# Directed graph convolution in 64x64 blocks instead of masked 128x128 products

## What was changed

`convolve` takes a pair of graphs. Each graph has two products with all 128 senders and 64 receivers (an upper and a lower column block), then two with 64 senders and 64 receivers. The second two of the odd graph use the other two quadrants of the array, for which VectorE writes masked blocks to the other half of the partitions (`moved_attn`, in `find_scales`, after the diagonals) and ScalarE copies the halves of two projections (`moved_values`). In the opening and in attention some VectorE operations change places.

```diff
+FIRST_NODES, SECOND_NODES = slice(0, SIDE), slice(SIDE, P)
...
+            moved_attn = e[:, GROUP - 1, :].rearrange("p (q n) -> p q n", q=PAIRS)
+            moved_values = (sb("moved_values", [P, FEATS], stack=one_kind), e.rearrange("p g n -> p (g n)")[:, 0:FEATS])
...
-            def convolve(t, g):
+            def convolve(t, pair):
+                even, odd = 2 * pair, 2 * pair + 1
                 pe.wait_ge(attnT_ready, t + 1)
-                pe.wait_ge(proj_ready, proj_nth(t, g, MATS - 1) + 1)
-                if g == GROUP - 1:
-                    pe.wait_ge(conv_ready, nth(t, 1))
-                into = conv_bank[g][:, 0:FEATS]
-                pe.matmul(into, attnT[:, 0, g, :], proj[:, g, 0, :], start=True, stop=False)
-                pe.matmul(into, attnT[:, 1, g, :], proj[:, g, 2, :], start=False, stop=True).then_inc(conv_in_psum, 1)
+                pe.wait_ge(proj_ready, proj_nth(t, odd, MATS - 1) + 1)
+                for g in (even, odd):
+                    if g == GROUP - 1:
+                        pe.wait_ge(conv_ready, nth(t, 1))
+                    for nodes, side in ((FIRST_NODES, 0), (SECOND_NODES, 1)):
+                        pe.matmul(conv_bank[g][nodes, 0:FEATS], attnT[:, side, g, nodes], proj[:, g, 2 * side, :],
+                                  start=True, stop=False)
+                for nodes, side in ((FIRST_NODES, 1), (SECOND_NODES, 0)):
+                    last = pe.matmul(conv_bank[even][nodes, 0:FEATS], attnT[nodes, side, even, nodes],
+                                     proj[nodes, even, 2 * side, :], start=False, stop=True)
+                last.then_inc(conv_in_psum, 1)
+                pe.wait_ge(moved_attn_ready, t + 1)
+                pe.wait_ge(moved_ready, nth(t, odd))
+                for nodes, senders in ((FIRST_NODES, SECOND_NODES), (SECOND_NODES, FIRST_NODES)):
+                    last = pe.matmul(conv_bank[odd][nodes, 0:FEATS], moved_attn[senders, pair, :],
+                                     moved_values[pair][senders, :], start=False, stop=True)
+                last.then_inc(conv_in_psum, 1)
...
                 convolve(t, 0)
-                convolve(t, 1)
                 if kind(t + 1) == "D":
                     project(t + 1, 0)
-                    convolve(t, 2)
-                    convolve(t, 3)
+                    convolve(t, 1)
...
+            def move_values(t, pair):
+                odd = 2 * pair + 1
+                act.wait_ge(proj_ready, proj_nth(t, odd, MATS - 1) + 1)
+                if pair:
+                    act.wait_ge(diag_done, nth(t, GROUP - 1))
+                for senders, home, side in ((FIRST_NODES, SECOND_NODES, 1), (SECOND_NODES, FIRST_NODES, 0)):
+                    act.activation(moved_values[pair][home, :], proj[senders, odd, 2 * side, :], ACT.Copy)\
+                       .then_inc(moved_ready, 1)
...
                 d_exponent(t)
+                if t:
+                    move_values(t, 0)
...
                 take_hT_high(t + 1, 1)
+                if t == 0:
+                    move_values(t, 0)
...
+                move_values(t, 1)
                 if kind(t + 1) == "D":
                     d_norm(t, 0)
...
                                              diag[t % HALVES][:, g:g + 1]).then_inc(diag_done, 1)
+                odd = dT_bank[:, :].rearrange("p (q b n) -> p q b n", q=PAIRS, b=2)[:, :, 1, :]
+                dve.wait_ge(diag_done, nth(t, GROUP - 1))
+                for senders, home, mask in ((FIRST_NODES, SECOND_NODES, lower_t), (SECOND_NODES, FIRST_NODES, upper_t)):
+                    last = dve.tensor_tensor(moved_attn[home, :, :], odd[senders, :, senders],
+                                             mask[senders, senders].unsqueeze(1).to_broadcast([SIDE, PAIRS, SIDE]), ALU.mult)
+                last.then_inc(moved_attn_ready, 1)
                 dve.scalar_tensor_tensor(denom[:, :], exp_sum[:, :], 1e-10, delta_sum[:, :], ALU.mult, ALU.add)\
                    .then_inc(d_denom_done, 1)
...
                         take_head_scores(v + SETS)
+                    take_probsT(v)
                     for n, what in FILLS_AFTER.get(v - 1, ()):
                         if what[0] == "V":
                             take_late_value(n, int(what[1]))
-                    take_probsT(v)
+                    if v % SETS == 0 and v:
+                        finish((v // SETS - 1) // GROUP, (v // SETS - 1) % GROUP)
                     if v % SETS == 0 and v + SETS < UNITS:
                         take_head_scores(v + SETS + 1)
-                    if v % SETS == 0 and v:
-                        finish((v // SETS - 1) // GROUP, (v // SETS - 1) % GROUP)
...
+            take_hT_low(0, 1)
             split_first_low(0)
-            take_hT_low(0, 1)
```

More of the change, by code:

```diff
@@ L162, in build @@
         v_bias, qk_bias = sb("v_bias", [P, FEATS]), sb("qk_bias", [P, 2, CHUNKS])
-        minus_q_bias, edge, minus_edge = sb("minus_q_bias", [P, CHUNKS]), sb("edge", [P, 1]), sb("minus_edge", [P, 1])
+        minus_q_bias, edges = sb("minus_q_bias", [P, CHUNKS]), sb("edges", [P, 2])
+        edge, minus_edge = edges[:, 0:1], edges[:, 1:2]
         head_value = sb("head_value", [P, HALVES, GROUP, HEADS, WIDE])
@@ L225, in build @@
             sem("d_delta_done"), sem("diag_done"), sem("d_denom_done"), sem("d_r_done"), sem("d_r2_done"), sem("minus_r_done"))
+        moved_ready, moved_attn_ready = sem("moved_ready"), sem("moved_attn_ready")
         d_dT_in_psum, attnT_ready, conv_in_psum, conv_ready = (
```

## What the kernel has to compute

```python
h = relu(layernorm(x))
a = softmax(h @ h.T / sqrt(384)) * adj
attn = a / (a.sum(-1) + 1e-10)
ctx = (attn * upper) @ (h @ Wl.T + bl) + diag(attn) * (h @ Ws.T + bs) + (attn * lower) @ (h @ Wr.T + br)
h = relu(layernorm(ctx) * gamma + beta)      # x = x + h where the layer ends
```

## Baseline

| | |
|---|---|
| time, median of 3 runs (us) | 363.01 (362.95 to 363.24) |
| profiled execution's own time / its span (us) | 363.11 / 361.3 |
| TensorE busy | 97% |
| VectorE busy | 82% |
| ScalarE busy | 45% |
| GpSimd busy | 33% |
| chain that ended last | TensorE 94%, ScalarE 2%, VectorE 1% |
| of it, lines 442 and 443 (`convolve`) | 4% + 4% |
| granted TensorE clock, mean | 0.995 |

### Profiler output for the unedited kernel

The page is one execution under the profiler, slowest core; times in us unless marked ns, Lnnn a source line. Parts: engine busy times, 40 slices in busy tenths (PEclk is TensorE's granted clock), DMA queues, the critical chain, the costliest instruction groups (busy, mean ns, idle before and its releaser), DMA issues.

```text
span 361.3 us, 7842 instructions; the slowest of 8 cores (359.8 to 361.3 us)
## 1 busy us (share of the span) xinstructions
PE 350.1 (97%) x2912; PEld 307.8 (85%) x2912; DVE 297.4 (82%) x978; ACT 162.0 (45%) x361; POOL 120.1 (33%) x203
## 2 busy tenths in 40 slices
PE   7999999999999999999999999999999999999975
PEld 6998898898898898899789789789789789778864
DVE  4889899899978868899868699799689997547984
ACT  3443344244251242235356531525431737967891
POOL 3200870773580672790591000000000218111221
PEclk9999999999999999999999999999999999999998
DMA  7999830100201300210010003200000000000101
GB/s 176 287 254 277 171 133 19 49 0 2 66 2 29 104 1 14 73 46 2 2 52 16 0 1 112 87 2 0 2 0 0 3 0 2 1 25 26 45 26 69
DMA packets 9621, 19.63 MB, mean 54 GB/s; under 512 B 1648, under 2 KB 6640, under 8 KB 9456
## 3 DMA queue, kind: packets, MB, share of 16 engines
q1 hardware_dynamic: 9584, 19.14, 18.8%
HBM read 17.57 MB, written 1.57 MB: 53 GB/s over the span
## 4 chain that ended last, share of the span: by engine, by line
PE 94%; ACT 2%; DVE 1%; issue 1%; POOL 0%; POOLq 0%; DVEq 0%
PE bank L120 23%; PE bank L122 22%; PE bank L121 22%; PE bank L366 4%; PE bank L442 4%; PE bank L443 4%; PE bank L563 3%; PE bank L411 2%; PE bank L654 2%; PE bank L647 2%; PE bank L630 2%; PE bank L447 1%; PE bank L433 1%; ACT scores L864 1%; PE bank L426 1%
## 5 line engine op out<-in xcount | busy, mean ns | idle before, releaser
L120 PE MATMUL bank<-weights_high,hT 128*128 128x384 f32 x285 | 100.1, 351 | 0.0
L121 PE MATMUL bank<-weights_low,hT 128*128 128x384 f32 x285 | 95.7, 336 | 1.7 <-issue 1.7
L122 PE MATMUL bank<-weights_high,hT 128*128 128x384 f32 x285 | 96.2, 338 | 0.0
L122 PEld LDWEIGHTS bank<-weights_high,hT 128*128 128x128 f32 x285 | 53.6, 188 | 1.9 <-issue 1.9
L120 PEld LDWEIGHTS bank<-weights_high,hT 128*128 128x128 f32 x285 | 53.7, 189 | 1.1
L121 PEld LDWEIGHTS bank<-weights_low,hT 128*128 128x128 f32 x285 | 53.8, 189 | 0.9
L973 DVE TENSOR_TENSOR proj<-bank,directed_bias 128x384 f32<-128x384 f32 x72 | 38.9, 552 | 9.9 <-PE bank L122 9.6
L120 PE MATMUL bank<-hT,weights_high 128*128 128x512 f32 x108 | 44.2, 410 | 0.5 <-ACT qkT L839 0.3
L122 PE MATMUL bank<-hT,weights_low 128*128 128x512 f32 x108 | 42.1, 390 | 0.0
L121 PE MATMUL bank<-hT,weights_high 128*128 128x512 f32 x108 | 42.1, 390 | 0.0
L747 ACT ACTIVATE h<-h,shift,rstd 128x384 f32<-128x384 f32 x24 | 17.0, 707 | 46.9 <-POOL shift L1401 46.9
(11 more groups left out here) (131 smaller groups left out, 712.3 us busy)
## 6 DMA issues: line engine op xcount, KB each, us to landing
raw_weights<-in_weights SPq DMA_DIRECT2D x17, 576.0 KB, 5.5
out<-features SPq DMA_DIRECT2D x8, 192.0 KB, 2.0
directed_bias<-in_directed_bias SPq DMA_DIRECT2D x1, 1152.0 KB, 19.9
features<-in_x SPq DMA_DIRECT2D x4, 192.0 KB, 3.7
features<-in_x SPq DMA_DIRECT2D x1, 768.0 KB, 13.8
raw_weights<-in_weights SPq DMA_DIRECT2D x3, 192.0 KB, 5.4
directed_bias<-in_directed_bias SPq DMA_DIRECT2D x3, 192.0 KB, 8.6
directed_gamma<-in_directed_gamma SPq DMA_DIRECT2D x1, 576.0 KB, 10.3
```

What stands on the lines that cost most here:

```text
L120: pe.matmul(out, left[0], right[0], start=start, stop=False)
L121: pe.matmul(out, left[0], right[1], start=False, stop=False)
L122: return pe.matmul(out, left[1], right[0], start=False, stop=stop)
```

## Timing with the edit

New time over old: 1.037, so slower.

The changed kernel takes 376.45 us (median of 4 runs, 376.16 to 377.52) against 363.04 (362.95 to 363.24): ratio 1.037, 95% interval 1.0351 to 1.039, or 13.4 us slower. The forecast was 364.8 with a range up to 368.5: the direction was right, the size was not. Two executions further down ran slow, with one die at a lower clock (388 us of the kernel before, 407 us of the one with early blocks); the ratios leave them out, the medians don't.

A forecast was written before the change was run, and what follows sets the result against it. TensorE was taken to bound the directed steps; +4.8 (wait) - 3.2 (smaller blocks) + 0.7 (added masks) - 0.5 (new order) = +1.8 us, giving 364.8 us, range 359.5 to 368.5.

The forecast's parts named there:

- TensorE bounds these steps: Directed steps: TensorE's chain ended last (94%) and never idles ahead of a convolution.
- the new wait outweighs the saving: Directed steps: +4.8 us of wait against 3.2 us saved; chances 0.57 slower, 0.31 faster, 0.12 within 0.2%.
- The wait was named: First pair's last quadrants wait for VectorE's masked block: 1.4, 2.6, 1.1 us late in steps 1 to 3; 4.8 us counted.
- Masks and last quadrants: First pair, after the last diagonal reduction: two small masks 0.5 us (estimated), then the last quadrants 0.65 us.
- gain a little on the stalled TensorE: Directed steps: VectorE doesn't slow with the stalled TensorE, so 4.8 of 5.1 us of lateness were counted.
- The added work: VectorE's added masks, where it is already busy over 90%, cost some 0.7 us more.
- The saving of smaller blocks: Convolution of two graphs: 2.25 us a pair instead of 2.58, taken as 0.35 saved, 4.2 us over twelve pairs.
- every pair that was not late by the wait: Convolution: the first pair loses three saves to the wait, leaving 9 x 0.35 = 3.2 us saved.
- The gain of VectorE's new order in the opening and in attention: Opening and attention: VectorE's new order may return 0.5 us.

The follow-up runs named there:

- with two abreast: Changed kernel without moved blocks: the odd graph's last two products take the even graph's quadrants, with no added masks, copies or waits; 372.42 us, ratio 1.0218.

## Review

### Why the prediction was right in direction and wrong in size

**The main cause.** TensorE waits in program order, with twelve of the sixteen passes of a pair of graphs done, for two small masked blocks that VectorE makes at the end of its backlog. Making the same blocks earlier in VectorE's order, with the same operations, shortened the directed steps from 155.6 to 147.0 us (143.6 before the change) and the kernel from 376.45 to 368.18. The wait, with the lowered clock behind it, is 8.6 of the 12.0 us lost in these steps; 1.5 of the 8.6 are the clock.

**That TensorE bounds these steps, and that the new wait outweighs the saving: right.** TensorE had no wait there before, so each new one went into the time. The direction came out for the reason given; the size failed because every term of the sum was too favourable to the change.

**The wait was named, and put at 4.8 us; it is 7.1 without the clock** (154.1 us of directed steps with the clock kept full, 147.0 with the blocks made early). The forecast had the first pair of graphs late by 1.4, 2.6 and 1.1 us in steps 1 to 3, and in time in steps 0, 4 and 5. Measured over the stretch from the last issue before the pair to the second issue after it, 2.93 us before, it was 4.87, 6.56 and 4.50 on a core with full clock: 1.9, 3.6 and 1.6 late, and 0.3 in step 4; in step 5 it was 0.7 late (4.15 against 3.41). Two terms were too small. Masks and last quadrants were put at 1.15 us after the diagonals; in step 2 they took 1.4 (94.83 to 96.27), the masks 0.6 of it instead of the 0.5 estimated. And VectorE came later, where the forecast had it gain a little on the stalled TensorE: its diagonals of step 2 ended 4.0 us after the pair began, and 4.6 after the change.

**The added work was put at 0.7 us and cost 3.9.** With the added masks and copies kept and the old products put back, the directed steps took 147.5 us against 143.6, of which 1.5 is one wait at the last graph of step 5. The forecast charged it for VectorE being over 90% busy, but the busy share doesn't tell the cost: step 1, where VectorE was 94% busy before, lost nothing, step 2, at 85%, lost 1.2 us. In step 2 TensorE waits for a projection that VectorE moves out behind the masks, and in step 5 for a bank that VectorE has not emptied. That ScalarE's copies have a part is not excluded.

**The saving of smaller blocks was put at 0.35 us a pair and is 0.14 to 0.18.** The passes themselves came out as forecast (2.24 us a pair against 2.25), but TensorE pays at the border: the first block pass issues 0.27 us after the last whole-array product, and the second product behind the pair 0.28 after the first, where whole products of a projection follow one another at 0.17. The Trainium skill, TensorEngine Tiling (Array Packing), Key Properties, says that changing the tiling mode drains TensorE; the trace agrees with these 0.1 us at either end. And the forecast counted the saving for every pair that was not late by the wait, 3.2 us; over all six steps some 0.5 remain.

**The lowered clock was not foreseen.** After the 2.9 us wait of step 2 seven of eight cores show the clock at half and took 1.6 to 2.9 us longer for the directed steps than the eighth, which kept it. With the wait filled by products that nobody reads, the clock stayed full on all cores and these steps took 154.1 instead of 155.6 us. Why one core kept its clock stays open.

**The gain of VectorE's new order in the opening and in attention was put at 0.5 us; none is seen.** The opening ends at 31.85 instead of 31.7 us, and the part behind the directed steps takes 186.0 instead of 185.4.

The parts add up for the median core: 8.6 for the wait and the clock, 3.9 for the added work, 0.5 less for the smaller blocks (147.0 with them and an early mask, 147.5 with the old products), together 12.0. That last 0.5 compares two kernels whose VectorE order also differs, so it is the least certain: with the smaller blocks steps 1, 3 and 4 were 0.25 to 0.33 us shorter each than with the old products, steps 2 and 5 some 0.2 longer. Of the other 1.4 us of the 13.4, 0.1 lie ahead of these steps and 0.6 behind them; where the rest lies and what causes them was not traced.

### What to carry to other kernels

Before a product is split so that it needs an extra operand, find where in the other engine's order that operand comes out, and compare it with when the bound engine arrives; the operand's own 0.6 us didn't matter, its place behind 4 us of other work did. Price work added to another engine by what the bound engine waits for behind it, and not by that engine's busy share: the same masks and copies cost nothing in a step where VectorE was 94% busy and 1.2 us in one where it was 85% busy. Half-size matmuls paid here only when all four quadrants ran abreast, 0.14 to 0.18 us a pair of graphs; with two abreast they lost 0.5. Each block of them pays an entry and an exit.

### What was not expected of the hardware

Eight float32 column-block passes of 0.32 us, two abreast, took 1.44 us, 0.16 over half of their sum; eight quadrant passes took 0.8 us four abreast and 1.43 two abreast. So with two abreast a pair of graphs is slower than with whole products (3.43 against 2.93 us from the issue ahead of it to the second one behind it). Of eight cores with the same 2.9 us idle wait, one kept its clock of 2.4 GHz and seven ran the next products at 1.2.
